# Three softmax attentions with a rotating set of PSUM banks, another order of steps, and later input loads

### What does this kernel compute?

```python
q, k, v = norm(x) @ Wq + bq, ctx @ Wk + bk, ctx @ Wv + bv     # layer 0 also rotates q and k (rope)
attn = softmax(q @ k.T * 16 ** -0.5)                          # layer 2 adds rel_bias and a mask first
x = x + tanh(g_xattn[i]) * ((attn @ v) @ Wo + bo)
```

### What does the change do?

The units and the four turned P of a step now take three banks in turn (`banked`, `bank_of`), with a semaphore for each turned P. VectorE makes the maxima at the front of its step (without rope, the sums stand between the second and the third and the reciprocals between the third and the fourth; with rope both come after them and after the first work); the turned P of 0 and 1 are copied by VectorE in a0 and a1, and by ScalarE all four in a2; the turned x is copied by ScalarE alone; the residual is last. GpSimd makes the reciprocal deviation (`rstd_of`) at the end of its step, and not ahead of `halve`. TensorE's order has p_turn 0 and 1 together, and `rec_turn` and `out_project` late in the step. The last three quarters of x and the 13 fill stores are issued from the SyncE list of a0, beside its context loads. Cut to the core:

```diff
+        def banked(u):
+            units = units_at(u)
+            turns = [(u, i) for i in range(4)]
+            return (first if u == 0 else []) + units[0:1] + turns[0:2] + units[1:2] + turns[2:3] + units[2:3] + turns[3:4]
         def bank_of(i):
-            return 4 if i >= len(order0) else i % 5
+            return i % 7 if i < len(order0) else 4 + i % 3
         def dve_turns(i):
-            return rel is None and (i == 0 or (i == 2 and not rope))
+            return rel is None and i < 2
 # sync
             load_ctx(1)
+            if beside:
+                beside(sp, 0)
             for ch in range(2, NCH):
                 sp.wait_ge(s["unit"], number(ch - 2, last_ctx))
                 load_ctx(ch)
+                if beside:
+                    beside(sp, ch - 1)
 # gpsimd
-                if 0 <= u - 1 < B:
+                if 0 <= u - 1 < B and not rope:
                     widen(u - 1)
-                if rstd_at(u) is not None:
-                    rstd_of(rstd_at(u))
                 if 0 <= u < B:
                     halve(u, 0)
+                if 0 <= u - 1 < B and rope:
+                    widen(u - 1)
+                if 0 <= u < B:
                     halve(u, 1)
...
                         rotate(CT * ch + int(n[1]))
+                if rstd_at(u) is not None:
+                    rstd_of(rstd_at(u))
 # vector
-                if 0 <= u - 1 < B and not rope:
-                    sums(u - 1)
-                    reciprocals(u - 1)
                 if live:
                     shift(u, 0)
                     shift(u, 1)
-                if 0 <= u - 1 < B and rope:
+                if behind and not rope:
                     sums(u - 1)
                 if live:
                     shift(u, 2)
-                if 0 <= u - 1 < B and rope:
+                if behind and not rope:
                     reciprocals(u - 1)
...
                 if live and dve_turns(0):
                     pT_out(u, 0)
-                if 0 <= u - 1 < B:
-                    residual(u - 1)
+                    pT_out(u, 1)
+                if behind and rope:
+                    sums(u - 1)
+                    reciprocals(u - 1)
...
                     means(t)
+                if behind:
+                    residual(u - 1)
 # tensor
                 for ch, n in units[0:1]:
                     unit(ch, n)
-                if 0 <= u - 1 < B:
-                    rec_turn(u - 1)
                 if live:
                     p_turn(u, 0)
-                if 0 <= u - 1 < B:
-                    out_project(u - 1)
-                if live:
                     p_turn(u, 1)
                 for ch, n in units[1:2]:
                     unit(ch, n)
+                if behind and not rope:
+                    rec_turn(u - 1)
                 if live:
                     p_turn(u, 2)
                 for ch, n in units[2:3]:
                     unit(ch, n)
+                if behind and rope:
+                    rec_turn(u - 1)
+                if behind and not rope:
+                    out_project(u - 1)
                 if live:
                     p_turn(u, 3)
+                if behind and rope:
+                    out_project(u - 1)
 # setup, sync: x 1 to 3 and the fill are issued in a0 now
             load_x(0)
             prefetch(sp)
-            for q in range(1, 4):
-                load_x(q)
             sp.wait_ge(s["pad"], 2)
-            view = slot_rows.rearrange("(a b p) d -> a p b d", p=P, b=3)
-            for a in range(N_SLOT_TILES // 3):
-                sp.dma_start(view[a], pad[:, :, :]).then_inc(pad_out, 16)
```

More of the change, by code:

```diff
@@ L249, in load, with softmax_attention @@
             self.n["tables"] += 32
-def softmax_attention(nc, phase, c, x, gate, ctxT, given, x_in=None, biases=None, rope=None, rel=None):
+def softmax_attention(nc, phase, c, x, gate, ctxT, given, x_in=None, beside=None, biases=None, rope=None, rel=None):
     with ExitStack() as ctx:
@@ L303, in softmax_attention @@
         s_ps = ps("s_ps", [P, 4, 4, S])
-        pT_ps = ps("pT_ps", [P, 2, 4, P])
         oy_ps = ps("oy_ps", [P, 512])
-        a_ps = ps("a_ps", [P, 512])
+        w_ps = ps("w_ps", [P, 3, 512])
         o_ps = oy_ps[:, 0:D].rearrange("p (j t) -> p j t", j=KD)
@@ L310, in softmax_attention @@
         s = named_semaphores(nc, ctx, phase, "ctx_in0 ctx_in1 zeros pair consts bias_row stats means var_eps rstd xn xb "
-                             "unit k_act k_dve v_act x_act x_dve q_act t_dve t_pool turned_act turned_dve "
-                             "s_ps negm prob fold1 fold2 fold3 ssum rec wide rT_ps pT_ps pT0 pT1 o_ps o_sb oT y_ps x_new madd")
+                             "unit k_act k_dve v_act x_act q_act t_dve t_pool turned_act turned_dve "
+                             "s_ps negm prob fold1 fold2 fold3 ssum rec wide rT_ps pT_ps pT0 pT1 pT2 pT3 o_ps o_sb oT y_ps x_new madd")
         ctx_in = (s["ctx_in0"], s["ctx_in1"])
@@ L322, in softmax_attention @@
             order0 = ["k0", "k1", "v0", "v1", "x0", "x1", "q0", "q1"]
-            plan = ((("x0", 0), ("k0", 0)), (("x1", 0), ("k1", 0)), (("v0", 0), ("q0", 0)), (("v1", 0), ("q1", 0)))
+            plan = ((("k0", 0), ("x0", 0)), (("k1", 0), ("x1", 0)), (("v0", 0), ("q0", 0)), (("v1", 0), ("q1", 0)))
             first = []
@@ L335, in units_at, with bank @@
             return [(ch + d, n) for n, d in plan[u % CT] if ch + d < NCH]
-        sequence = [(0, n) for n in order0] + first + [v for u in range(B) for v in units_at(u)]
-        place = {v: i + 1 for i, v in enumerate(sequence)}
+        def banked(u):
+            units = units_at(u)
+            turns = [(u, i) for i in range(4)]
+            return (first if u == 0 else []) + units[0:1] + turns[0:2] + units[1:2] + turns[2:3] + units[2:3] + turns[3:4]
+        sequence = [(0, n) for n in order0] + [v for u in range(B) for v in banked(u)]
+        place = {v: i for i, v in enumerate(sequence)}
+        unit_place = {v: i + 1 for i, v in enumerate(v for v in sequence if isinstance(v[1], str))}
         def number(ch, n):
[L341 to L346, removed]
+            return unit_place[(ch, n)]
         def bank_of(i):
-            return 4 if i >= len(order0) else i % 5
+            return i % 7 if i < len(order0) else 4 + i % 3
+        def bank(a, b):
+            k = bank_of(place[(a, b)])
+            return s_ps[:, k, :, :].rearrange("p a s -> p (a s)") if k < 4 else w_ps[:, k - 4, :]
         ahead = 2 if rope else 0
@@ L479, in k_out @@
                     V.tensor_scalar(kM[:, ch % 2, j, 1, :], bank(ch, f"k{j}"), pair_mask[:, 1:2], None, ALU.mult).then_inc(s["k_dve"], 1)
-            def x_out(ch):
-                dve.wait_ge(s["unit"], number(ch, "x0"))
-                V.tensor_copy(xT[:, ch % 2, 0, :], bank(ch, "x0")).then_inc(s["x_dve"], 1)
             def rotations(t):
@@ L531, in pT_out @@
                     dve.wait_ge(s["o_ps"], u - 1)
-                V.tensor_copy(pT[:, u % 2, i, :, :], pT_ps[:, i % 2, :, :]).then_inc(s["pT0"] if i % 2 == 0 else s["pT1"], 1)
+                V.tensor_copy(pT[:, u % 2, i, :, :].rearrange("p a t -> p (a t)"), bank(u, i)).then_inc(s[f"pT{i}"], 1)
             def oT_out(t):
@@ L592, in work @@
                     k_out(ch, int(n[1]))
-                elif n == "x0":
-                    x_out(ch)
                 elif n[0] == "p":
@@ L611, in _ @@
                 live = 0 <= u < B
-                if 0 <= u - 1 < B and not rope:
-                    sums(u - 1)
-                    reciprocals(u - 1)
+                behind = 0 <= u - 1 < B
                 if live:
@@ L621, in _ @@
                     shift(u, 2)
-                if 0 <= u - 1 < B and rope:
+                if behind and not rope:
                     reciprocals(u - 1)
-                if 0 <= u - 1 < B and rel is not None:
-                    oT_out(u - 1)
                 if live:
                     shift(u, 3)
-                if 0 <= u - 1 < B and rel is None:
-                    oT_out(u - 1)
                 if u == 0:
@@ L632, in _ @@
                         work(ch, n)
-                for ch, n in units[0:1]:
-                    work(ch, n)
+                if rope:
+                    for ch, n in units[0:1]:
+                        work(ch, n)
                 if live and dve_turns(0):
                     pT_out(u, 0)
-                if 0 <= u - 1 < B:
-                    residual(u - 1)
+                    pT_out(u, 1)
+                if behind and rope:
+                    sums(u - 1)
+                    reciprocals(u - 1)
+                if not rope:
+                    for ch, n in units[0:1]:
+                        work(ch, n)
+                    if behind:
+                        oT_out(u - 1)
                 for ch, n in units[1:2]:
[L640 to L643, removed]
+                    work(ch, n)
                 for t in norms_at(u):
                     norm(t)
+                if behind and rope:
```

(90 more changed lines are left out.)

### Where does the old version spend its time?

One profiled execution on the slowest core, in us unless ns is written; L12 is line 12 of the kernel. 1 busy time (PEld: TensorE's weight loads), 2 busy tenths in 40 slices (PEclk: granted clock), 3 DMA queues, 4 the chain that ended last, 5 costly groups with the idle time before them and its releaser, 6 DMA issues. The chain is left out here.

```text
span 2933.9 us, 40400 instructions
## 1 busy us (share of the span) xinstructions
PE 2215.1 (75%) x12940; PEld 1477.4 (50%) x12941; DVE 1259.9 (43%) x3708; ACT 1066.5 (36%) x2773; POOL 1005.0 (34%) x1008
## 2 busy tenths in 40 slices
PE   3878876993599857788699977878621788858797
PEld 2656653551255535555466645555311466547554
DVE  3666656662011155565322265655456010055543
ACT  1556661110133235556412155656300222134332
POOL 3666753333011135455300034444300233217400
PEclk9999988996799979899899999999655899975699
DMA  6000000001511120000300000000030333233101
GB/s 169 8 16 9 9 12 14 0 0 52 218 39 40 32 72 15 9 15 1 74 0 0 8 15 9 16 8 2 1 116 1 130 87 89 54 116 103 45 0 57
DMA packets 82768, 122.04 MB, mean 42 GB/s; under 512 B 12044, under 2 KB 66095, under 8 KB 79024
## 3 DMA queue, kind: packets, MB, share of 16 engines
q1 hardware_dynamic: 72768, 103.06, 11.0%
q0 software_dynamic: 9552, 16.95, 2.5%
q10 hardware_dynamic: 288, 0.00, 0.0%
HBM read 89.42 MB, written 31.48 MB: 41 GB/s over the span
## 5 line engine op out<-in xcount | busy, mean ns | idle before, releaser
L708 ACT ACTIVATE a_p<-a_s_ps,a_negm 128x128 f32<-128x128 f32 x1536 | 433.3, 423 | 287.4 <-DVE a_negm L507 175.8
L409 POOL TENSOR_TENSOR a_fold<-a_p 128x512 f32<-128x512 f32 x192 | 242.8, 1269 | 270.1 <-ACT a_p L708 270.1
L882 PE MATMUL a_pT_ps<-c_ident,a_p 128*128 128x128 f32 x1536 | 248.1, 298 | 5.6 <-ACT a_p L708 3.8
L882 PEld LDWEIGHTS a_pT_ps<-c_ident,a_p 128*128 128x128 f32 x1536 | 206.7, 156 | 60.7 <-issue 44.4
L162 PE MATMUL f_h_ps<-f_xT,f_w 128*128 128x512 f32 x512 | 227.0, 602 | 9.2 <-ACT f_xT L132 4.7
L661 ACT ACTIVATE a_pT<-a_pT_ps 128x512 f32<-128x512 f32 x288 | 180.7, 629 | 89.6 <-PE a_pT_ps L882 88.3
L904 PE MATMUL a_oy_ps<-c_ident,a_wide 128*128 128x128 f32 x192 | 45.4, 323 | 190.2 <-ACT a_o_sb L661 144.5
L507 DVE TENSOR_REDUCE a_negm<-a_s_ps 128x4 f32<-128x512 f32 x256 | 160.3, 668 | 49.8 <-PE a_s_ps L872 49.8
L139 ACT ACTIVATE f_h<-f_h_ps,f_b 128x512 f32<-128x512 f32 (+1 forms) x128 | 88.0, 688 | 257.1 <-PE f_h_ps L162 257.1
L162 PEld LDWEIGHTS f_h_ps<-f_xT,f_w 128*128 128x128 f32 x512 | 98.3, 194 | 128.0 <-issue 127.5
L775 PE MATMUL a_oy_ps<-in_sb_wo,a_oT 128*128 128x256 f32 x384 | 136.2, 488 | 11.5 <-DVE a_oT L539 2.2
(11 more groups left out here) (377 smaller groups left out, 4586.5 us busy)
## 6 DMA issues: line engine op xcount, KB each, us to landing
ce_w<-in_f_w SPq DMA_DIRECT2D x16, 1024.0 KB, 7.9
in_sb_cT<-in_ctxT SPq DMA_DIRECT2D x16, 512.0 KB, 4.0
ga_nm<-neg_max_dram SPq DMA_DIRECT2D x64, 128.0 KB, 3.1
slot_rows<-pad SPq DMA_DIRECT2D x13, 387.0 KB, 10.8
ro_xs<-slot_rows SPq DMA_DIRECT2D x39, 129.0 KB, 2.1
rows_dram<-rows SPq DMA_DIRECT2D x4, 1056.0 KB, 12.0
x_sb<-in_x SPq DMA_DIRECT2D x4, 1024.0 KB, 10.4
ro_wg<-in_f_gate SPq DMA_DIRECT2D x1, 4096.0 KB, 13.2
```

Of the source, the lines that this page charges most:

```text
L409: G_.tensor_tensor(fold1[:, two, :, :], p[:, u % 2, two, :, 0:S // 2], p[:, u % 2, two, :, S // 2:S], ALU.add).then_inc(s["fold1"], 1)
L708: e = nc.scalar.activation(p[:, u % 2, i, a, :], s_ps[:, i, a, :], ACT.Exp, scale=(1.0 if rel is None else -1.0), bias=negm[:, u % 2, i, a ...
L882: last = nc.tensor.transpose(pT_ps[:, i % 2, a, :], p[:, u % 2, i, a, :], ident[:, :])
```

### How fast was the old version?

| | us |
|---|---|
| median of three runs | 2941.74 (2939.66 to 2942.15) |
| profiled execution, time | 2936.1 |
| profiled execution, span | 2933.9 |
| TensorE busy in the span | 2215.1 (75%) |
| VectorE busy | 1259.9 (43%) |
| ScalarE busy | 1066.5 (36%) |
| GpSimd busy | 1005.0 (34%) |
| ScalarE's exponents, line 708 | 433.3, idle ahead of them 287.4 |
| TensorE turning the reciprocals, line 904 | 45.4, idle ahead of it 190.2 |

### Faster or slower?

Run time went down by 3.6%.

The changed kernel takes 2835.25 us (median; 2830.27 to 2838.15), the kernel before, on the same chip, 2941.94 us: a ratio of 0.9637, with a 95% interval of 0.962 to 0.9654. That is 107 us less. The profiled execution has a span of 2828.1 us, 105.8 us under that of before.

The account below looks back on a forecast made before the run. TensorE, the fullest engine in the three attentions, was taken as the bound, idling 234 us. Gains of 150 (idle) + 20 (clock) + 23 (start) = 193 us took 2941.7 to about 2749; predicted 2750 us, range 2695 to 2835.

Parts of the forecast that it names:

- The main cause of the gain: Attention steps: moving deviation behind folds and sums behind at least two maxima cuts the loop that makes TensorE wait.
- The start: Before a0: without the 13 fill stores the barrier could fall near 9 us, giving about 23 us.
- I take 150 of the 234 us as won: Three attentions together: of TensorE's 234 us idle time, 150 us is won.
- what is added is small: Attention steps: copies change engine, none is new; later reciprocals and projection fit if the residual ends before the next weighing.
- The sentence on the banks: Attention steps: three banks take away the shorter waits between a unit and its copy; no separate size given.
- the clock term: Three attentions: 20 us more won, since TensorE loses clock after a long idle.
- The rival: Late projection holds residual, weighing and next maxima, 1 us in each of 96 steps: about 3015 us; slower given 0.03.

### Why was the prediction wrong?

The forecast was 2750 us with a range up to 2835 us, and 2835.25 us came out: the right direction, and little more than half of the forecast gain, 107 us for 192. That the time lies so close to the end of the range says nothing for the reasoning; the spread of the four runs is larger (2830.27 to 2838.15 us).

**The main cause of the gain was named rightly.** The forecast said that once per chunk GpSimd waits for VectorE's means before it folds, that VectorE's sums wait for the folds and hold the next maxima, and that exponents and TensorE wait for those. Moving GpSimd's deviation to the end of its step, and nothing else, took the kernel before from 2936.2 to 2874.1 us. With the sums moved behind two maxima as well, a1 took 342.7 us, as long as with the whole change (341.3 us; 390.0 before). The long step of four, 17 to 18 us before, is gone in the changed kernel. So the gain is made up, by the traces, of about 25 us at the start, 64 us from the late deviation, 29 us from the late sums and the rest in a1, and 15 us more in a0, and a2 then gives back 26 us of it.

**The start was sized rightly.** Forecast were 23 us from the fill stores and the rest of x leaving the setup; a0 begins 25.3 us earlier (9.7 for 35.0 us), and the first matmul 23.7 us. This part was not run alone; the two traces show it. The issues cost little that can be seen in a0: behind its first step (12.9 us), the steps beside the stores take 9.8 to 10.6 us, as those behind the last store do, but for one of 11.2 us.

**The step that failed is "I take 150 of the 234 us as won", with "what is added is small".** The three attentions gave 82.8 us (43.2, 48.7 and -9.1), for the 170 us forecast with the clock. Over the whole stages, with the same number of matmul instructions, TensorE's idle time fell from 254 to 181 us, by 73 us and not by 150: by 38 us in a0, 31 us in a1 and 4 us in a2. The forecast spread one share of the idle time over all three stages, and took the new places of the sums, of the turned reciprocals (`rec_turn`) and of the projection (`out_project`) as free. In a2 they were not. Its steps grew from 10.0 to 10.8 us to 11.5 to 13.4 us and ate the whole stall that had been removed, a2 going from 399.9 to 409.0 us.

**In a2 two moves each cost the gain.** TensorE runs its list in order. The change took two pieces of work that could run while the exponents were made, and put them behind the waits for the turned P and the second unit; TensorE then waits 68.7 us of 380 us there, 50.1 of them for the bank of the second unit, and the moved work lies between the last exponents and the next scores. The length of a2 in us, by the place of VectorE's sums and of these two pieces:

| | sums ahead of the maxima | sums behind two maxima |
|---|---|---|
| pieces early on TensorE | 383.2 (kernel before, deviation late); 388.1 (changed kernel otherwise) | 411.5 (kernel before, deviation late) |
| pieces late on TensorE | 418.1 (changed kernel otherwise) | 409.0 (changed kernel) |

With the sums late and the pieces early, TensorE waits 63.0 us in 380 us for the reciprocals. With the pieces late, putting only the sums back in front gave nothing (2832.9 for 2835.3 us in all). With the sums in front, putting the pieces back into the gap, with the product that they need made earlier on VectorE, took the kernel from 2832.9 to 2812.9 us and a2 from 418.1 to 388.1 us. So a2 loses by either move, and wins only with both undone. Of those 30 us, 11 are idle time; 19 are the same matmul instructions done in less busy time, with the clock at 0.96 instead of 0.90.

Two things were not taken apart. The change also swapped the units of two steps of four, k now ahead of x: the second unit, a turned x, waits for the copy of k, which ScalarE and VectorE make one after the other (0.80 and 0.75 us), and 31.2 of the 50.1 us are there. The kernel with a2 at 388.1 us kept this swap, so that against the 383.2 us little is left for it there; what it costs in the changed kernel is open. And why a2 loses where a1 gains is only partly settled. One group of maxima takes about 1.0 us in a2 and 0.68 us in a1, and ScalarE copies all four turned P in a2 between its exponents, where VectorE copies two in a1. In the kernel before with the deviation late, TensorE waited at the turned reciprocals 62.8 us in 360 us of a1 and 52.4 us in 363 us of a2. With the sums late as well this became 48.9 us in 325 us of a1, less, and 63.0 us in 380 us of a2, more.

**The sentence on the banks was wrong for two stages of three.** The forecast had three banks remove the waits between a unit and its copy. With the old sharing put back, a1 took 341.5 us (341.3 with three in turn) and a2 412.4 (409.0); only a0 rose, from 357.1 to 378.5 us. Such waits stood in the kernel before in a0 alone, 25.6 us in 370 us. Six items per step on three banks always repeat the same places, seven rotate. Counting the items would have shown it beforehand.

**Of the clock term about half came.** Forecast were 20 us, and by TensorE's busy time it was less: the same matmul instructions took 9.3 us less busy time over the three stages: 4.8 and 17.9 us less in a0 and a1, where the granted clock rose from 0.93 and 0.89 to 0.98 and 0.96, and 13.5 us more in a2, where it went from 0.93 to 0.92 (whole stages). A clock lower by 0.01 over 400 us is, as an estimate, 4 us of work at full speed, so it explains only a part of those 13.5 us; the rest is open. What a low clock costs is seen in the timeline after: some time behind an idle time of 2.23 us a projection ran 2.07 us, where one in the next step, behind an idle time of 1.35 us, takes 1.13 us.

```profile
1742.58 0.66 PE L830 MATMUL a_w_ps<-c_ident,a_xn 128*128 128x128 f32 x4 [2.23 <-DVE a_kM L492]
...
1744.02 2.07 PE L778 MATMUL a_oy_ps<-in_sb_wo,a_oT 128*128 128x256 f32 x4
...
1757.47 1.13 PE L778 MATMUL a_oy_ps<-in_sb_wo,a_oT 128*128 128x256 f32 x4
```

The granted clock of 1744.0 to 1746.8 us is 0.50, the lower of TensorE's two levels (1.2 for 2.4 GHz), and 1.00 from 1756.5 to 1758.5 us:

```profile
1744.00:1746.80 2.80, 2.78 (x9) 2.23 (x10) 0.97 (x3) 0.58 (x1) 2.72 (x4) 0.50 0.03 6
```

The Trainium skill, "TensorE: Matmul & The Clock Gate", section "HAM oscillation — how this bites in real kernels", tells of a kernel that waits in every tile and begins each next tile at the lower clock. This trace agrees in part: work behind a wait ran at the lower clock in some steps, with those 2.07 us for 1.13, but not in all. Behind an equal idle time of 2.24 us, at 1830.59 us, the projection took 1.13 us.

**The rival did not come.** The way to a slower kernel was a late projection that holds the residual, and the residual the next weighing. In a1 TensorE waited only 2.7 us for the residual in 312 us, and no such wait stands among those of a2. VectorE did wait for the projection ahead of the residual, 27.9 us in 380 us of a2 (12.0 before), but its next maxima waited for the scores, 57.3 us, and not for the residual. The cost came by TensorE's own order and the late sums.

### What carries over to other kernels?

Idle time that one stall causes can be won back, but price it stage by stage, from the long step against its neighbours: here 7 us in one step of four, and nothing in the other three. Work that an in-order engine does while it would have waited anyway cost nothing here, and the same work behind the wait did; before moving it, look where the engine will then stand still. Two moves that belong together (late sums, late use of them) need a run for each and for both, since here each hid what the other cost. When buffers are taken in turn, count the uses per step: if the count is a multiple of the number of buffers, nothing rotates.

### What was not expected of the hardware?

The same stores took SyncE about twice as long to issue while the DMA engines were busy. At the start before, 13 fill stores took 19.88 us to issue, 1.5 us each, with the DMA engines busy 97% of the first 35 us; issued beside the attention, three took 2.24 us, 0.75 us each, with the DMA engines busy 50% of the time from 28.0 to 30.2 us. That the full queues are the reason was not tested.
